# Reordering gather matrices, sort and un-permute in a quantile graph layer

## The diff under test

In five places the order or the waiting changes. The bank with the turned keys is listed after the first group's own rows are counted, so that the first group's matrices wait for one bank instead of two. The columns of a group are ordered by tile and then slot, where they were ordered by slot and then tile; the keys and matrices are then addressed in one run (or one per tile). VectorE makes the matrices of groups 6 and 7 before it sorts the five-slot class (class 2), where it made them after. The small matmul that tells every partition of the removed pairs comes after the second tile of the second move of own rows, where it came after the first. The un-permute of batch 1 is cut into its three tiles, and these and batch 2 stand between the steps of the last batch.

```diff
--- before.py
+++ after.py
@@ -128,7 +128,7 @@
         r0, nt, slots = CLASSES[k]
         group_cols.append((len(pe_cols), nt * (s1 - s0)))
         assert nt * (s1 - s0) <= HOT_COLS
-        pe_cols += [(k, t, s) for s in range(s0, s1) for t in range(nt)]
+        pe_cols += [(k, t, s) for t in range(nt) for s in range(s0, s1)]
     NPE = len(pe_cols)
     assert NPE == sum(nt * slots for _, nt, slots in CLASSES)
     SCALAR_HOTS = {1: 3}
@@ -140,9 +140,9 @@
         if GROUPS[g][0] not in ROW_TILES:
             for a in range(first, first + n, ROWS):
                 ROW_BANKS.append(("keys", a, min(ROWS, first + n - a)))
-                if len(ROW_BANKS) == 1:
-                    ROW_BANKS.append(("turned", 0, 1))
         rows_through.append(len(ROW_BANKS))
+        if g == 0:
+            ROW_BANKS.append(("turned", 0, 1))
         if g == 1:
             LATE = len(ROW_BANKS)
     GATHER_BANKS = [5, 6, 7]
@@ -337,17 +337,16 @@
             k, s0, s1 = GROUPS[g]
             nt = CLASSES[k][1]
             if k in ROW_TILES:
-                rows_k = class_rows[k]
                 if nt == 1:
-                    return rows_k[:, s0:s1, :].rearrange("p (s t) m -> p s t m", t=1)
-                return rows_k[:, :, :].rearrange("p (t s) m -> p s t m", t=nt)[:, s0:s1, :, :]
-            return key_row[:, row_at[g]:row_at[g] + nt * (s1 - s0), :].rearrange("p (s t) m -> p s t m", t=nt)
-
-        def hot_of(g, t):
-
-            k, s0, s1 = GROUPS[g]
+                    return class_rows[k][:, s0:s1, :].rearrange("p s m -> p (s m)")
+                return class_rows[k][:, :, :].rearrange("p (t s) m -> p t (s m)", t=nt)[:, :, s0 * P:s1 * P]
+            return key_row[:, row_at[g]:row_at[g] + nt * (s1 - s0), :].rearrange("p n m -> p (n m)")
+
+        def like_keys(g, flat):
+
+            k, _, _ = GROUPS[g]
             nt = CLASSES[k][1]
-            return hot_buffers[g % HOT_BUFFERS][:, t, 0:nt * (s1 - s0) * P].rearrange("p (s t m) -> p s t m", t=nt, m=P)
+            return flat.rearrange("p (t x) -> p t x", t=nt) if k in ROW_TILES and nt > 1 else flat
 
         hot_buffers = [a[:, i * hot_size:(i + 1) * hot_size].rearrange("p (t n) -> p t n", t=T)
                        for a in (gather_hot, adj_flat) for i in range(2)]
@@ -832,7 +831,7 @@
                         dve.wait_ge(rows_out, rows_through[g])
                     if g >= HOT_BUFFERS:
                         dve.wait_ge(gathered_sum, g - HOT_BUFFERS + 1)
-                note(nc.vector.tensor_scalar(hot_of(g, t), keys_of(g), node_key[:, t:t + 1], None, ALU.is_equal),
+                note(nc.vector.tensor_scalar(like_keys(g, hot_buffers[g % HOT_BUFFERS][:, t, 0:n * P]), keys_of(g), node_key[:, t:t + 1], None, ALU.is_equal),
                      gather_hot_ready)
                 made["gather_hot"] += 1
 
@@ -1192,9 +1191,9 @@
             gather_hot_through(4)
             sort_together([(4, 0)])
             gather_hot_through(5)
-            sort_together([(2, 0)])
             read_flags()
             gather_hot_through(7)
+            sort_together([(2, 0)])
             sort_together([(1, 0)], {2: [decide]})
             for r in UNPLACE_BY_VECTOR:
                 unplace_tile(r)
@@ -1283,8 +1282,7 @@
                 act.wait_ge(scalar_hot_ready, done)
                 ts = range(T - SCALAR_HOTS[g], T)
                 for i, t in enumerate(ts):
-                    act.activation(off_key[:, i * n * P:(i + 1) * n * P].rearrange(
-                        "p (s t m) -> p s t m", t=CLASSES[GROUPS[g][0]][1], m=P), keys, ACT.Abs, bias=node_key[:, t:t + 1],
+                    act.activation(like_keys(g, off_key[:, i * n * P:(i + 1) * n * P]), keys, ACT.Abs, bias=node_key[:, t:t + 1],
                                    scale=-1.0).then_inc(off_ready, 1)
                 for i, t in enumerate(ts):
                     act.wait_ge(off_ready, done + i + 1)
@@ -1587,9 +1585,9 @@
                                             start=False, stop=True, skip_group_check=True)
                 last.then_inc(y_left[q + 1], 1)
 
-            def unplace_batch(n):
-
-                r0, nt = batch_tiles[n]
+            def unplace_batch(n, tile=None):
+
+                r0, nt = batch_tiles[n] if tile is None else (tile, 1)
                 if n == 0:
                     pe.wait_ge(flag_ready, 1)
                     for g in range(len(GROUPS)):
@@ -1656,7 +1654,7 @@
                 pe.wait_ge(spread_ready, 1)
                 nc.tensor.matmul(all_ps, ones_f[0:TOPS, :], spread[0:TOPS, :, :], start=True, stop=True).then_inc(told, 1)
 
-            move_own(1, [tell] + [lambda: None] * 4)
+            move_own(1, [lambda: None, tell] + [lambda: None] * 3)
             gather(1)
 
             def late_row(i):
@@ -1687,12 +1685,14 @@
             last_layer(2)
             subtract_part(1, 1)
             subtract_part(2, 0)
-            unplace_batch(1)
             subtract_part(2, 1)
+            sum_class(0)
+            unplace_batch(1, 1)
+            hidden_layer(3)
+            unplace_batch(1, 2)
+            last_layer(3)
+            unplace_batch(1, 3)
             unplace_batch(2)
-            sum_class(0)
-            hidden_layer(3)
-            last_layer(3)
             unplace_batch(3)
             with pe.If(general_taken(pe) > 0):
                 pe.wait_ge(all_stored, 1)
```

## The computation

```python
def reference(x, adj, nodemask, W1, b1, W2, b2):   # x (8, 1024, 64) f32, adj (8, 1024, 1024), one graph per core
    h = relu(layernorm(x))
    adj_ = adj with self-loops
    # where a node has more than 10 neighbours, every skip-th of them (skip = (m + 1) // 2) is removed, both ways
    adj_d = dilate(adj_, nodemask)
    vals = where(adj_d > 0, h[None, :, :], big)     # per node, the h rows of its neighbours
    sv = sort(vals, axis=neighbours)
    agg = 0.25 * q(0.25) + 0.5 * q(0.5) + 0.25 * q(0.75)   # linear-interpolated quantiles per channel
    y = relu((h + agg) @ W1 + b1) @ W2 + b2         # 64 -> 128 -> 64
    return x + y * nodemask
```

## The kernel as it stood

| | |
|---|---|
| median of 3 runs | 114.71 us (114.14 to 115.51) |
| the profiled execution | 115.43 us; span of its slowest core (core 1) 113.6 us, of the others 110.5 to 112.8 us |
| busy, share of the span | TensorE 74%, VectorE 71%, ScalarE 51%, GpSimd 19% |
| chain that ended last, by engine | TensorE 41%, VectorE 37%, DMA 9%, ScalarE 3% |
| mean granted TensorE clock of core 1 | 0.934 |

### One profiled run, no edit

One profiled execution on the slowest core, in us unless ns is written; L12 is line 12 of the kernel. 1 busy time (PEld: TensorE's weight loads), 2 busy tenths in 40 slices (PEclk: granted clock), 3 DMA queues, 4 the chain that ended last, 5 costly groups with the idle time before them and its releaser, 6 DMA issues.

```text
span 113.6 us, 4103 instructions; the slowest of 8 cores (110.5 to 113.6 us)
## 1 busy us (share of the span) xinstructions
PE 84.4 (74%) x1714; PEld 70.0 (62%) x1714; DVE 80.3 (71%) x307; ACT 57.7 (51%) x147; POOL 21.5 (19%) x76
## 2 busy tenths in 40 slices
PE   0000999949989839999999608999999998987500
PEld 0000323535769739999999508978999965985400
DVE  1592199899639999999999999999419998000410
ACT  5044688218569902467999996022859435002000
POOL 7991891600000000000537500000000000000000
PEclk9999999999999999999999995589999997699965
DMA  2969995000003670000000000000000000000030
GB/s 70 204 157 317 336 362 218 3 0 0 6 7 51 185 147 1 9 6 6 0 6 6 0 0 6 0 0 6 6 0 0 6 3 0 6 0 0 0 96 14
DMA packets 2930, 6.35 MB, mean 56 GB/s; under 512 B 796, under 2 KB 1372, under 8 KB 2908
## 3 DMA queue, kind: packets, MB, share of 16 engines
q1 hardware_dynamic: 2908, 6.05, 18.7%
HBM read 5.51 MB, written 0.54 MB: 53 GB/s over the span
## 4 chain that ended last, share of the span: by engine, by line
PE 41%; DVE 37%; DMA 9%; issue 3%; ACT 3%; SPq 2%; ACTq 0%
PE ps L1517 11%; DMA adj_in_sb<-in_adj 9%; DVE gather_hot L835 8%; PE ps L1548 6%; PE ps L1612 6%; DVE adj_in_sb L835 5%; DVE arena L990 4%; DVE arena L997 4%; PE ps L1419 3%; PE ps L1577 3%; PE ps L1558 2%; PE ps L1442 2%; PE ps L1456 1%; DVE onehot L816 1%; PE ps L1543 1%
## 5 line engine op out<-in xcount | busy, mean ns | idle before, releaser
L1517 PE MATMUL ps<-h_parts,adj_in_sb 128*128 128x64 bf16 x576 | 20.8, 202 | 0.3 <-DVE adj_in_sb L835 0.3
L1517 PEld LDWEIGHTS ps<-h_parts,adj_in_sb 128*128 128x128 f16 x576 | 20.2, 104 | 0.9 <-issue 0.9
L990 DVE TENSOR_TENSOR arena<-arena 128x256 f32<-128x256 f32 (+5 forms) x45 | 14.3, 341 | 4.8 <-ACT arena L1310 4.0
L1517 PE MATMUL ps<-h_parts,gather_hot 128*128 128x64 bf16 x456 | 14.0, 193 | 0.2 <-DVE gather_hot L835 0.2
L997 DVE TENSOR_TENSOR arena<-arena 128x256 f32<-128x256 f32 (+5 forms) x42 | 13.9, 348 | 0.0
L1517 PEld LDWEIGHTS ps<-h_parts,gather_hot 128*128 128x128 f16 x456 | 13.6, 98 | 0.5 <-issue 0.5
L1212 ACT ACTIVATE signs<-adj_in_sb,below 128x1024 f16<-128x1024 f32 x8 | 9.2, 1151 | 8.4 <-DMA adj_in_sb<-in_adj 8.2
L1417 PE MATMUL ps<-key_rows,ones_h 2*128 2x512 f16 x4 | 2.1, 536 | 11.7 <-ACT signs L1212 11.7
L1306 ACT ACTIVATE arena<-ps,kept 128x64 f32<-128x64 f32 x29 | 6.6, 348 | 7.7 <-DVE kept L933 5.3
L682 POOL TENSOR_TENSOR weighed<-arena,wgt 128x64 f32<-128x64 f32 (+1 forms) x8 | 3.1, 420 | 35.3 <-DVE wgt L969 32.9
L1318 ACT ACTIVATE diag<-ident,wgt 128x128 f32<-128x128 f32 x32 | 9.7, 411 | 0.0
(11 more groups left out here) (205 smaller groups left out, 163.3 us busy)
## 6 DMA issues: line engine op xcount, KB each, us to landing
adj_in_sb<-in_adj SPq DMA_DIRECT2D x8, 512.0 KB, 11.1
class_rows<-turned_rows SPq DMA_DIRECT2D x1, 416.0 KB, 5.0
x_sb<-in_x SPq DMA_DIRECT2D x1, 256.0 KB, 3.3
table<-h_sb SPq DMA_DIRECT2D x1, 256.0 KB, 7.3
place_row<-turned_rows SPq DMA_DIRECT2D x1, 256.0 KB, 5.0
out<-yb SPq DMA_DIRECT2D x2, 128.0 KB, 2.8
class_rows<-turned_rows SPq DMA_DIRECT2D x1, 224.0 KB, 5.2
class_rows<-turned_rows SPq DMA_DIRECT2D x1, 64.0 KB, 6.7
```

The costliest lines, as they stand in the source:

```text
L990: firsts.append(larger and note(nc.vector.tensor_tensor(exchange_at(k, m, c, larger), exchange_at(k, m, c, first), exchange_at(k, m, c, se ...
L1517: last = nc.tensor.matmul(gathered_ps[bank_of[g]][:, j, :], hot[:, t, j * P:(j + 1) * P], h_parts[:, t, part, :], start=(t, j, part) == (0 ...
```

## On the chip

Faster: a run takes 5.9% less time than it did.

The changed kernel takes 108.06 us (median of 4 runs, 107.13 to 108.55) where the kernel before took 115.11 us (median of 4, 114.14 to 115.96): the ratio is 0.9405, with an interval of 0.9298 to 0.9511. The forecast of 105.2 us was 2.9 us too low and its range of 102.8 to 108.5 us holds the result, close to its upper end.

The account below looks back on a forecast made before the run. VectorE was taken to set the pace from 33 us, TensorE close behind. The last sort ends 1.9 + 4.0 = 5.9 us earlier; with the tail, the last un-permute starts 9.7 us earlier: 105.2 us, range 102.8 to 108.5.

Parts of the forecast that it names:

- VectorE's first gather matrix starts 1.9 us earlier and the chain moves up with it: Start of VectorE's chain: the first matrix waits only for the copied key row, so the whole chain moves up 1.9 us.
- TensorE's wait for the spread matrix: TensorE's move of own rows: the move to the second tile fills the 2.32 us in which it waited.
- With the matrices ahead of the sort, gather 6 starts earlier at full clock, and the last sort doesn't wait for gather 7's copy: Gathers 6 and 7: gather 6 starts about 4 us earlier; the last sort's 3.96 us wait vanishes.
- TensorE gets to the last class sum about when the sort ends: Start of the tail: TensorE arrives about when the last sort ends, at 90.4 us, about 1.4 us sooner at most.
- From there the tail takes 6.8 us to the last un-permute, with 2.7 us for the class sum, as TensorE stays mostly at full clock: Last stretch: 7.1 us of steps less overlaps of 0.3, so the last un-permute starts at 97.2 us, not 106.89.
- The other terms: Tail after the class sum: copy 0.3, tile 0.75, hidden layer 0.5, tile 0.75, last layer 0.6, tile with batch 2 1.5 us.
- Columns by tile bring almost nothing: Six-run matrices: up to 1.6 us quicker, almost none counted, and about the same for new small waits.

## Afterwards

### Why the prediction was right in direction and 2.9 us too low

The main cause of the gain is that VectorE makes the matrices of gathers 6 and 7 before it sorts the five-slot class. TensorE then no longer stands idle ahead of gather 6 (3.13 to 3.44 us on seven of the eight cores before, 2.65 on the eighth) and runs that gather at full clock (3.24 us for 105 matmuls, 4.55 to 5.76 before), and VectorE's last sort no longer waits for gather 7. Done alone on the kernel before, this takes the time from 115.54 to 111.18 us, 3.4% by the ratio; undone alone in the changed kernel, it gives 111.17 us in place of 108.06, 2.4% by the ratios. The next in size is the first gather matrix that no longer waits for the turned keys: undone alone it gives 110.85 us, 1.7% or 1.9 us by the ratios. The main reason that the forecast was too low is the last stretch of the kernel, in which the last class sum ran largely at half clock: 4.79 us where 2.7 were forecast.

Point by point:

- *VectorE's first gather matrix starts 1.9 us earlier and the chain moves up with it.* Right. Over the eight cores the first matrix started at 32.39 us before and at 30.43 us after (medians), 2.0 us. With the wait put back it started 2.1 us later and the last sort ended 2.5 us later. TensorE's wait for the spread matrix (2.23 to 2.33 us before) fell to 0.17 us or less, as forecast; what the later place of that small matmul is worth by itself was not tried.
- *With the matrices ahead of the sort, gather 6 starts earlier at full clock, and the last sort doesn't wait for gather 7's copy.* The mechanism was right. TensorE waited 3.4 us for VectorE ahead of gather 6 on the core that was read, and its granted clock was 0.50 in the 5.8 us behind; after the change it ran at 1.00 there. With the sort put back the wait (3.14 us) and the clock of 0.50 came back together. The page "TensorE: Matmul & The Clock Gate" of the Trainium skill (What's actually happening) says that the clock is gated by how busy the array has been; both traces agree, with 0.50 behind the wait and 1.00 without one. With the sort put back the clock held on one core of eight in spite of the same wait, and there the last sort waited for 1.36 us, against 2.74 to 3.83 on the others: the clock made about half of that wait. The size was read too high: 3.96 us was the last sort's wait on the slowest core, core 1, while the median of the eight cores was 2.90 us. Gather 6 took 5.76 us on core 1 and on core 7, the two with the long wait, and 4.55 to 4.77 on the other six. That is 1.1 us of the miss.
- *TensorE gets to the last class sum about when the sort ends.* Right: it waited 0.7 to 1.1 us for it on all eight cores.
- *From there the tail takes 6.8 us to the last un-permute, with 2.7 us for the class sum, as TensorE stays mostly at full clock.* This is the step that failed. The class sum took 4.38 to 5.38 us, median 4.79, where it took 2.78 on every core before: 2.0 us lost, and the granted clock in it was 0.50 on the core that was read, with 5.38 us. The other terms held: from the last sort's end to the start of the last un-permute tile it took about 8.7 us, 1.9 more than forecast (an estimate, the median over the cores with that start put at two thirds of the row of three tiles). On the core that was read, the clock fell after the short matmuls of the linear layers and the splits, when TensorE was busy for 3.86 of 4.50 us and then for 0.60 of 1.70. This isn't the wait for the sort alone. With the old order of the tail the class sum took 2.78 us on all cores, but the clock fell on five of them all the same and slowed the un-permute, and the tail (from the last sort's end to the end of the span) was as long, 15.57 us against 15.55. Nor was the fall new: in the kernel before, the un-permute of batch 1 took 3.25 to 3.34 us on three cores and 2.26 on the other five, and core 1, which the forecast read, is one of the three. With one un-permute tile put into the wait, one core of eight kept full clock and the median tail fell to 14.39 us. So the new tail filled the waits of the last layers, and most of that was paid back at half clock: it gained 0.9 us. What makes the clock fall there on some cores and not on others stays open.
- *Columns by tile bring almost nothing.* Too low. The eight matrices of group 2 took 2.72 us in place of 4.24. With the old columns put back, the kernel took 109.36 us in place of 108.06, and the last sort ended 0.8 us later after the first matrix. The rest of the 1.5 us was taken up by VectorE's wait for ScalarE's input to the quantile weights, 0.45 to 1.15 us on six of the eight cores, which vanishes with the old columns.

The sum can be redone with these. The terms gave 9.7 us less. Take off 2.0 for the class sum, 1.1 for the last sort's wait, and 0.9 because the tail of core 1, from which the forecast started, was 0.9 us longer than the median (17.36 against 16.45, with the slow un-permute in it); add 0.8 for the columns. That makes 6.5 us, where the spans fell by 7.3 (medians of the cores, 111.85 to 104.55). Most of the remaining 0.8 us was gained ahead of the last sort's end, which came 6.3 us earlier where these terms give 5.6, and no run says by what. So the result stayed within the range partly by luck: two gains of about 0.8 us each, which the forecast had not counted, made up for a part of the 4.0 us that its tail and its reading of one core had too much.

The losses from undoing one part each are 2.4% for the sort, 1.7% for the banks, 1.0% for the tail and 1.0% for the columns (differences of the ratios), beside 5.95% for the whole change. Each ratio is uncertain by about 1%, so that they sum to about the whole proves little, and the order of the first two and the worth of the last two are carried by the traces more than by the times.

### What to carry to other kernels

Where one engine makes the input of another and also has work that is needed late, put the feeding work first: the 5 us sort held nothing up when it came after the matrices, and ahead of them it cost TensorE's wait, on most cores its clock afterwards, and a second wait of the first engine for the second. Read a wait on all cores before using it as a term; the slowest core's was a third above the median here (3.96 against 2.90 us). When small waits at the end are filled, ask at which clock the long matmuls behind them will run: the gain in order can be paid back there.

### What else the runs showed of the hardware

**A comparison was slower through a view with three slots outside.** Before, the 128x768 matrices of group 2 (three slots by two tiles, read through a view with the slots outside) took 602 to 605 ns each on core 1, 4.24 us for eight, and after, with the two tiles outside, 2.72 us for eight. Group 3 of the same class has two slots by two tiles, the same kind of view, and its eight 128x512 matrices took 2.19 us both before and after. Three slots alone aren't slow: the matrices of group 1, also 128x768 but with one tile, so that the keys lie in one run, took 407 ns each before and 406 after. The page "VectorE: DVE Perf Modes" of the Trainium skill (What auto-detection actually checks) states that the mode that uses both ports wants the outermost dimension even or equal on both sides; the fast matrices agree with it, two tiles or two slots outside. The slow ones agree only if the result, which lies in one run, counts as such and not as three slots like the source; no run here shows which. The views of source and result were not varied one by one, so that rule is supported and not isolated.

**An issue gap in TensorE's stream.** In the changed kernel TensorE stood still in gather 1 for a time that no semaphore explains, here on core 0:

```profile
41.43 0.78 PE L1515 MATMUL ps<-h_parts,gather_hot 128*128 128x64 bf16 x21
43.44 0.73 PE L1515 MATMUL ps<-h_parts,gather_hot 128*128 128x64 bf16 x19 [1.23 <-issue]
```

Six of the eight cores had it, with 0.53 to 1.23 us, and these are the six on which VectorE waited for ScalarE's input to the quantile weights. With the old columns seven cores had it (0.25 to 1.38 us) and none had that wait of VectorE, whose slower matrices covered it. With the sort put back, again seven had it, and VectorE's wait followed it from core to core: 0.44 us where the gap was 0.54, 1.20 where it was 1.29, none where there was none. On three cores of the runs with the sort put back, with the tail put back and with a tile ahead the gap was 2.18 to 2.45 us, and the 123 matmuls behind it took 5.31 us in place of 3.76. The kernel before had no such gap in this gather, and neither had any core when the first matrix waited for two banks again. There TensorE waited for the spread matrix ahead of the gather, for 2.23 to 2.33 us on all cores before and for 1.54 to 1.63 us on seven cores with the two banks; the eighth had no such wait and stood still for 2.75 us in the move of own rows just ahead, again with no semaphore that explains it. The gap may so be hidden under that wait; what causes it was not tried and stays open.
